# Merged layernorm and head projection, earlier small loads, and a moved rounding slot in a two-layer network

## What was changed

Four things. The loads of the small feed-forward weights are issued in the first block, after its constants, and not at the start of the feed-forward's block. Layernorm and `project_narrow` become one block; it no longer ends on its stores, the keys of the first group are asked for by SP ahead of the queries, and the next block waits for the stores where it needs them. In a round of the softmax both halves of the total stand ahead of the last R fill, and the inversion ahead of the last rounding. In the linear attention GpSimd spreads the queries of the first chunk in the block before, and keys are turned one tile later.

```diff
@@ Opening.issue_rest
         self.consts.issue(sp)
+        self.small.issue(sp)
@@ project_narrow, TensorE
-                for i in range(4):
-                    project(i)
+                def project_chunk(c):
+                    project(2 * c)
+                    project(2 * c + 1)
+
+                ln.tensor_start(pe)
+                ln.variance(pe, 0)
+                weights.wait(pe)
+                ln.tensor_rest(pe, lambda c: project_chunk(c) if c < 2 else None)
+                project_chunk(2)
                 for g in range(NC):
                     project_values(g)
-                for i in range(4, len(items)):
-                    project(i)
+                project_chunk(3)
@@ project_narrow, ScalarE
-                act.wait_ge(stored[0], 32)
-                tiles.load_keys(act, scratch, 0)
@@ project_narrow, SP
+                weights.issue(sp)
                 store(0)
                 store(1)
                 sp.wait_ge(stored[0], 32)
+                tiles.load_keys(sp, scratch, 0)
                 tiles.load_queries(sp, scratch, 0)
                 store(2)
                 store(3)
-                for c in range(1, NC):
-                    sp.wait_ge(stored[c], 32)
@@ softmax_over_heads, TensorE
                     for j in range(HALF):
+                        if j == HALF - 1 and g + 1 < GROUPS:
+                            sum_half(g + 1, 0)
+                            sum_half(g + 1, 1)
                         if g + 3 < GROUPS:
                             fill("R", g + 3, j)
-                        if j == 2 and g + 1 < GROUPS:
-                            sum_half(g + 1, 0)
-                    if g + 1 < GROUPS:
-                        sum_half(g + 1, 1)
@@ softmax_over_heads, ScalarE
-                    if g + 3 < GROUPS:
-                        for j in range(HALF):
+                    for j in range(HALF):
+                        if j == HALF - 1 and g + 1 < GROUPS:
+                            invert(g + 1)
+                        if g + 3 < GROUPS:
                             round_slot(g + 3, j)
-                    if g + 1 < GROUPS:
-                        invert(g + 1)
@@ GatedProjections.pool
+        pool.wait_ge(self.elu_done, 1)
+        for r in range(4):
+            nc.gpsimd.tensor_scalar(self.q_spread[:, :, r], self.q[:, chunk(0)].rearrange("p (t x) -> p t x", t=4),
+                                    self.w["head_cols"][:, r:r + 1], 0.0, ALU.mult, ALU.add).then_inc(self.first_spread, 1)
@@ linear_attention, TensorE
+                scores(0)
                 turn(0)
-                scores(0)
...
-                    if t % 4 == 1 and t // 4 + 1 < NC:
+                    if t % 4 == 2 and t // 4 + 1 < NC:
                         turn(t // 4 + 1)
@@ linear_attention, ScalarE
-                for r in range(4):
-                    spread_queries(0, r)
                 by_token(0)
...
-                        if t % 4 == 2:
+                        if t % 4 == 3:
                             by_token(c + 1)
```

More of the change, by code:

```diff
@@ L704, in __init__ @@
         self.v_cleared = s.sem("v_padded_cleared")
+        self.stored = [s.sem(f"chunk{c}_stored") for c in range(NC)]
     def rows(self, scratch, which, t, par):
@@ L724, in load_keys, with project_narrow @@
                               self.rows(scratch, 1, t, par)[:, :, tile(g % NT)]).then_inc(self.k_loaded[b], 16)
-def project_narrow(nc, n, wq, wk, wv, bq, bk, bv, tiles, scratch):
+def project_narrow(nc, norm, const, x, n, weights, tiles, scratch):
+    w, vec, bv = weights.tiles["hs_w"], weights.tiles["hs_vec"], weights.tiles["hs_v_b"]
+    wq, wk, wv = (w[:, tile(i)] for i in range(3))
+    bq, bk = vec[:, 0:1], vec[:, 1:2]
     with ExitStack() as stack:
@@ L731, in project_narrow @@
         rest = s.sb("rest", [P, 2, T])
+        acc = s.ps("acc", [P, 8, CW])
+        ln = LayerNorm(nc, norm, const, x, n, acc, NormTiles(s))
+        s.sb("below_exps", [P, 3 * CW])
         parts = s.sb("parts", [P, 2, PARTS, T], BF16)
-        acc = s.ps("acc", [P, 8, CW])
         projected = s.sem("projected")
@@ L740, in project_narrow @@
         v_read = s.sem("v_read")
-        stored = [s.sem(f"chunk{c}_stored") for c in range(NC)]
+        stored = tiles.stored
         items = [(w, c) for c in range(NC) for w in range(2)]
@@ L748, in project @@
                     w, c = items[i]
+                    ln.wait(pe, c)
                     if i >= 4:
@@ L754, in project_values @@
                 def project_values(g):
+                    if g == 0:
+                        ln.wait(pe, NC - 1)
                     for j in range(4):
@@ L784, in values @@
                                             bv[:, None, :].broadcast_to([P, 4, P]), ALU.add).then_inc(v_read, 1)
+                for c in range(3):
+                    ln.scale(dve, c)
+                weights.wait(dve)
                 for c in range(NC):
@@ L788, in _ @@
                     less_hi(2 * c + 1)
-                    if c:
+                    if c == 0:
+                        ln.scale(dve, 3)
+                    else:
                         values(c - 1)
@@ L810, in middle @@
                     nc.scalar.activation(parts[:, w, 1, chunk(c)], rest[:, w, chunk(c)], ACT.Copy).then_inc(mid_done, 1)
+                nc.scalar.preload_act_table_set("natural_log_exp_and_others")
+                ln.square(act, 0)
+                ln.square(act, 1)
+                ln.root(act, 0)
+                ln.square(act, 2)
+                ln.root(act, 1)
+                ln.square(act, 3)
+                ln.root(act, 2)
+                weights.wait(act)
                 for i in range(2):
                     high(i)
+                ln.root(act, 3)
                 for c in range(NC):
@@ L928, in _ @@
                 tiles.load_keys(sp, scratch, 2)
+                for c in range(1, NC):
+                    sp.wait_ge(tiles.stored[c], 32)
                 tiles.load_queries(sp, scratch, 1)
@@ L933, in _ @@
                         sp.wait_ge(k_loaded[g % K_BUFS], STACK * (g // K_BUFS + 1))
+                        if (g + K_BUFS) % 4 == 0 and g + K_BUFS < NT:
+                            sp.wait_ge(tiles.stored[(g + K_BUFS) // 4], 32)
                         tiles.load_keys(sp, scratch, g + K_BUFS)
@@ L1053, in exponentiate @@
                         act.wait_ge(accumulated, g - 1)
+                    if g == 0 and j == 0:
+                        for c in range(1, NC):
+                            act.wait_ge(tiles.stored[c], 32)
                     nc.scalar.activation(ex[:, g % 2, places(j)], slot[:, no % SLOTS], ACT.Exp,
@@ L1664, with __init__ @@
     ITEMS = [(m, c) for c in range(NC) for m in range(2)]
-    def __init__(self, nc, s, const, n, xg, w, vec, ps, before, hand, work):
+    def __init__(self, nc, s, const, n, xg, w, vec, ps, before, hand, work, q_spread):
+        self.q_spread = q_spread
+        self.first_spread = s.sem("first_queries_spread")
         self.nc, self.const, self.n, self.xg, self.w, self.vec, self.ps, self.before = nc, const, n, xg, w, vec, ps, before
@@ L1749, in pool @@
         pool.wait_ge(self.v_padded, 16)
+        pool.wait_ge(self.elu_done, 1)
+        for r in range(4):
+            nc.gpsimd.tensor_scalar(self.q_spread[:, :, r], self.q[:, chunk(0)].rearrange("p (t x) -> p t x", t=4),
+                                    self.w["head_cols"][:, r:r + 1], 0.0, ALU.mult, ALU.add).then_inc(self.first_spread, 1)
+        pool.wait_ge(self.first_spread, 4)
     def vector(self, dve):
@@ L1788, in vector, with linear_attention @@
             elu(i)
-def linear_attention(nc, const, x, q, k, v_ext, v_pad, w, vec):
+def linear_attention(nc, const, x, q, k, v_ext, v_pad, first_q_spread, w, vec):
     with ExitStack() as stack:
         s = Scope(nc, stack, "la")
-        q_spread = s.sb("q_spread", [P, NT, 4, P])
+        q_spread = s.sb("q_spread", [P, NT - 4, 4, P])
         k_tok = s.sb("k_by_token", [P, NT, P])
@@ L1820, in linear_attention, with spread_of @@
         added = s.sem("x_added")
+        def spread_of(t):
+            return first_q_spread[:, t] if t < 4 else q_spread[:, t - 4]
         with nc.Block(no_gpsimd_drain=True) as block:
@@ L1834, in scores @@
                 def scores(t):
-                    if t % 4 == 0:
-                        pe.wait_ge(spread, t + 4)
+                    if t % 4 == 0 and t:
+                        pe.wait_ge(spread, t)
                     if t:
@@ L1840, in scores @@
                         rows = slice(32 * j, 32 * j + 32)
-                        last = nc.tensor.matmul(qk[:, j], k[rows, tile(t)], q_spread[rows, t].rearrange("p r q -> p (r q)"),
+                        last = nc.tensor.matmul(qk[:, j], k[rows, tile(t)], spread_of(t)[rows].rearrange("p r q -> p (r q)"),
                                                 start=True, stop=True, tile_position=(32 * j, 0))
@@ L1894, in spread_queries @@
                 def spread_queries(c, r):
```

(18 more changed lines are left out.)

## The computation

```python
x = x + causal_attention(layernorm(x))        # 16 heads of 64
x = x + modulated_ffn(layernorm(x)); x = x + channel_attention(layernorm(x)); x = x + modulated_ffn(layernorm(x))
# attention with softmax over the heads, 16 heads of 8
q, k, v = (layernorm(x) @ W.T + b for W, b in ((Wq, bq), (Wk, bk), (Wv, bv)))   # reshaped to heads
scores = einsum('bqnd,bknd->bnqk', q, k) / sqrt(8)
attn = softmax(scores, axis=1)                # over n, the heads
x = x + einsum('bnqk,bknd->bqnd', attn, v) @ Wo.T + bo
x = x + mix_ffn(layernorm(x))
x = x + linear_attention(layernorm(x))        # cumulative k v state, gated q and k, elu + 1
x = x + mix_ffn(layernorm(x))
```

## The kernel as it stood

| what | value |
|---|---|
| median of 3 runs | 2572.57 us (2572.11 to 2574.88) |
| the profiled execution's own time | 2570.66 us |
| its span | 2568.8 us |
| PE busy | 2313.2 us (90%) |
| DVE busy | 1854.5 us (72%) |
| ACT busy | 1611.9 us (63%) |
| POOL busy | 1060.7 us (41%) |

### Profiler output for the unedited kernel

How to read it: one execution, slowest core, us unless ns; L and a number is a source line. 1 busy time by engine, 2 the same in 40 slices (tenths; PEclk the granted TensorE clock), 3 DMA queues, 4 the chain that set the end, 5 groups by cost and what they waited for, 6 DMA issues and landing times. The chain is left out here.

```text
span 2568.8 us, 34860 instructions
## 1 busy us (share of the span) xinstructions
PE 2313.2 (90%) x13619; PEld 871.5 (34%) x13619; DVE 1854.5 (72%) x1623; ACT 1611.9 (63%) x1968; POOL 1060.7 (41%) x420
## 2 busy tenths in 40 slices
PE   5999999999999998885899999999999999999788
PEld 2444444444444443442222222222222222222254
DVE  5564646465555550452899999999999999999666
ACT  2333343333333333444899999999999999997633
POOL 1676767677776765000133332323333232333200
PEclk7999999999999998997899999999999999999989
DMA  3010101000010101002101011110201111010000
GB/s 97 5 38 10 31 9 31 17 23 21 19 26 14 34 2 53 36 0 74 28 14 17 13 24 19 16 16 14 30 13 17 15 16 16 14 17 7 16 2 18
DMA packets 215602, 56.63 MB, mean 22 GB/s; under 512 B 197264, under 2 KB 209296, under 8 KB 215056
## 3 DMA queue, kind: packets, MB, share of 16 engines
q1 hardware_dynamic: 214576, 54.21, 10.6%
q10 hardware_dynamic: 864, 0.20, 0.0%
HBM read 29.05 MB, written 4.19 MB: 13 GB/s over the span
## 5 line engine op out<-in xcount | busy, mean ns | idle before, releaser
L912 POOL TENSOR_TENSOR hs_exps<-hs_exps,hs_r_total 128x2560 f32<-128x2560 f32 x64 | 361.7, 5651 | 838.1 <-ACT hs_r_total L1064 838.1
L563 ACT ACTIVATE aa_probs<-aa_slots_and_acc 128x1024 f32<-128x1024 f32 (+1 forms) x320 | 286.3, 895 | 516.6 <-PE aa_slots_and_acc L494 300.3
L591 POOL TENSOR_TENSOR aa_den<-aa_den,aa_probs 128x1024 f32<-128x1024 f32 (+3 forms) x264 | 532.9, 2019 | 98.0 <-ACT aa_probs L563 75.7
L1046 ACT ACTIVATE hs_rounded<-hs_slot 128x1024 bf16<-128x1024 f32 x512 | 488.2, 1070 | 17.1 <-PE hs_slot L969 17.0
L1054 ACT ACTIVATE hs_exps<-hs_slot 128x1024 f32<-128x1024 f32 x512 | 476.3, 1054 | 20.7 <-PE hs_slot L969 20.3
L1120 DVE TENSOR_TENSOR hs_exps<-hs_exps,hs_total 128x2048 f32<-128x2048 f32 (+1 forms) x192 | 393.5, 2104 | 26.2 <-ACT hs_total L1061 26.2
L658 DVE TENSOR_REDUCE aa_part_max<-aa_slots_and_acc 128x2 f32<-128x1024 f32 (+3 forms) x288 | 304.4, 1086 | 117.6 <-PE aa_slots_and_acc L469 74.7
L969 PE MATMUL hs_slot<-l1a_q_stack,l1a_k_tile 48*128 48x512 bf16 x2048 | 354.5, 388 | 21.5 <-DMA l1a_k_tile<-part_scratch 15.2
L961 PE MATMUL hs_slot<-hs_maxima,net_w_neg_ident_bf 128*128 128x512 bf16 x1024 | 287.5, 384 | 73.7 <-DVE hs_maxima L1100 73.7
L507 PE MATMUL aa_slots_and_acc<-aa_probs,aa_values 128*64 128x512 f32 (+3 forms) x1280 | 307.7, 560 | 0.0
L1108 DVE TENSOR_TENSOR hs_part_sums<-hs_exps 128x2048 f32<-128x2048 f32 x128 | 290.1, 2303 | 8.4 <-ACT hs_exps L1054 8.4
(11 more groups left out here) (238 smaller groups left out, 2418.5 us busy)
## 6 DMA issues: line engine op xcount, KB each, us to landing
aa_across_swapped<-aa_across SPq DMA_DIRECT2D x128, 128.0 KB, 2.3
l1a_k_tile<-part_scratch SPq DMA_DIRECT2D x756, 16.0 KB
l0b_w_ff_tw<-in_ff_tw SPq DMA_DIRECT2D x2, 2048.0 KB, 10.5
l1a_v_padded<-l1a_v_by_token SPq DMA_DIRECT2D x256, 16.0 KB, 2.0
part_scratch<-ph_parts SPq DMA_DIRECT2D x8, 384.0 KB, 3.4
l1a_q_stack<-part_scratch SPq DMA_DIRECT2D x48, 64.0 KB
first_w_trig<-in_trig SPq DMA_DIRECT2D x1, 2048.0 KB, 9.6
aa_weights<-in_aa_pairs SPq DMA_DIRECT2D x8, 192.0 KB, 2.3
```

The lines of the kernel that those rows point to most:

```text
L563: nc.scalar.activation(probs_of(step[2:])[:, :, a:], sl[:, :, a:], ACT.Exp, scale=1.0 / 8.0).then_inc(act_read, 1)
L591: nc.gpsimd.tensor_tensor(dst, dst, src, ALU.add).then_inc(added, 1)
L912: nc.gpsimd.tensor_tensor(e, e, rtot[:, None, :].broadcast_to([P, POOL_HEADS, CW]), ALU.mult).then_inc(pool_scaled, 1)
L1046: nc.scalar.activation(rounded[:, g % 2, places(j)], slot[:, no % SLOTS], ACT.Copy).then_inc(read, 1)
```

## Timing with the edit

The kernel now needs 0.65% less time.

The changed kernel takes 2557.95 us (2554.37 to 2558.36), against 2573.73 us for the kernel before in the same comparison (2572.11 to 2576.05). The ratio is 0.9935, with a 95% interval from 0.9922 to 0.9949: about 17 us faster by the ratio, 15.8 us by the medians. The prediction was 2580 us, slower. One execution of the whole change, run again for the experiments, took 8566.65 us in a slow state and is left out of every time given here.

The account below looks back on a forecast made before the run. The prediction took ScalarE's chain of inversion, fourth rounding and exponentials to delay every softmax round. Its terms, +24 - 12 - 2.5 - 4 + 2.5 = +8 us, gave 2580 us, range 2552 to 2592.

Parts of the forecast that it names:

- the delay of each round: Softmax rounds: fourth rounding between inversion and exponentials delays each by about 0.35 us, 22 us more over 63 rounds, up to 28.
- VectorE's lost wait: Softmax rounds: VectorE's 0.27 us of waiting for the inverse goes, but it only waits later, for exponentials.
- the four spreads: Linear attention: four query spreads, 2.56 us ahead of the first scores, move to GpSimd, 2.5 us less.
- TensorE's 15.17 us wait for keys: Head of the softmax stage: about 12 us of this idle time go, with layernorm merged, keys first, stores not awaited.
- The wait that the prediction named: First block: twelve early loads stand before the output weights that VectorE waits for, 2.5 us more.
- The feed-forward's 4 us: Feed-forward: the small weights' 2.9 us wait goes and their large followers start earlier, 4 us less.
- Stated rival: Softmax rounds: VectorE sets the length, so removing its 0.27 us wait gains 17 us, time 2540 us; chance of faster 0.27.

## Review

### Why the prediction was wrong

**What the change gained.** The kernel became about 17 us faster by three stages that stand outside the softmax's rounds. With the merged layernorm and head projection alone it took 2565.13 us against 2575.07 (ratio 0.9960), and with the linear attention's part alone 2568.54 us (0.9982). Early loading of the small weights shows about 2 us in the feed-forward stage of the traces and nothing in the total (0.9999, interval 0.9987 to 1.0011). The new order of a softmax round, for which the prediction charged 24 us, costs little: alone it gave 1.0024 (1.0014 to 1.0034), and with everything but the order the kernel was 0.9926 of before, beside 0.9932 for the whole change. Without that charge the prediction's own sum is -16 us, close to what was measured. That is partly luck, since its other terms were off in both directions, as told below.

**The step that failed: the delay of each round.** The prediction held that the fourth rounding, 0.92 us, now stands ahead of the exponentials, that 0.32 us of idle time and an inversion about 0.25 us earlier make up for part of it, and that 0.35 us are left in each of 63 rounds, 22 to 24 us in all. The mechanism is in the trace: ScalarE's chain does set the start of the exponentials after the change (their wait for TensorE fell from 20.7 to 6.0 us on the page), and VectorE's lost wait came back as a wait for exponentials (33.1 us), as forecast. The size of one term was off. The inversion (ScalarE's three activations that turn the total into its inverse) starts 0.53 us earlier, not 0.25: TensorE took 4.21 us for two half-totals with a slot fill between them (1727.82 to 1732.03), and takes 3.70 us for both back to back. The fill's 0.32 us go, and about 0.2 us of start and end of a matmul group are paid once less. The net price of the rounding, 0.57 us, was nearly what had been counted (0.92 - 0.32 = 0.60), though 0.32 us was the idle time of every second round; in the others it was 0.19 us. So 0.57 - 0.53 = 0.04 us of delay is left where 0.35 was forecast. Rounds before alternate at 17.97 us in the mean; with the new order alone they take 17.98 us, 0.8 us over 61 rounds. The last two add 1.5 us, 1.05 us of it in a last round at a granted clock of 0.91 instead of 1.00.

What the prediction also missed is what set the round before: a loop through both engines, 18.74 us from VectorE's scaling to the next round's exponentials and 17.21 us from the exponentials to the next scaling, two rounds in 35.95 us. After the change ScalarE and TensorE set it alone (2.59 us from the inversion to the exponentials, 15.39 us back), and VectorE has time left in each round. The new loop is as long as the old one by coincidence of these terms. A small difference of two terms near each other, multiplied by 63, was given as if it were known to a tenth.

**The linear attention: one of two gains was not counted.** The prediction had 2.5 us, for the four spreads of 2.56 us ahead of the first scores. The stage fell by 8.0 us between the traces of the kernels before and after, and by 6.0 us with this part alone. The spreads gave 2.4 us, as forecast: TensorE's idle time from the stage's opening matmul to the end of its first tile fell from 3.83 to 1.43 us. The later turn of the keys, for which the prediction counted nothing, gave 2.9 us: before, it stood behind a sum into x, idle for 1.27 us, at two of its three places, and the two stretches between the first three sums fell from 19.66 to 18.20 us each. The rest, 0.6 us with the part alone and 2 us more in the whole change's first trace, is clock: TensorE ran the same 91 matmuls of the first tile at a mean granted clock of 0.81 in that execution, of 0.57 with the part alone and of 0.53 before. The price that the prediction did not see is small: beside GpSimd's spreads two of VectorE's last operations took 0.91 and 1.09 us instead of 0.68, and the projections end 0.6 us later. The Trainium skill's page "SBUF — State Buffer", section "Who interferes with whom", says that a VectorE instruction with two SBUF inputs contends with a GpSimd instruction that reads SBUF; these operations have two, and the trace agrees for them, though an operation of the same kind between them took 0.68 us beside the same spreads.

**The head of the softmax stage: right sign, wrong place.** The prediction took 12 us out of TensorE's 15.17 us wait for keys, because keys are asked for first and stores are not awaited. The keys did come early: they land 11.4 us ahead of the first scores, where before they landed just ahead of them. But the wait stayed, 16.36 us after, now for the queries that are asked for behind the keys. From the first of their issues to the landing they take 13.0 us, as before, and they land at 1200.07, the first scores starting at 1200.21. What went are 8.7 us of work ahead of the wait (28.7 to 20.0 us); projections of the first chunks now run inside the layernorm and three block ends are gone, and how much each of the two gives was not measured. Net -7.5 us in that pair of traces, about -9.7 us as the mean of four executions with this part (33.7 to 36.4) and four without (43.9 to 45.5). Why the queries take 13.0 us to land was not tried.

**The first block lost little.** The prediction charged 2.5 us because VectorE waits for output weights that are issued behind the twelve early loads. With the early loads these weights land at 19.9 to 20.6 us, without them at 17.5 to 18.0 us. In the trace of the changed kernel VectorE's first product of that block follows its last layernorm product at once, as before:

```profile
19.45 0.69 DVE L140 TENSOR_TENSOR net_normed<-aa_slots_and_acc,first_rstd 128x512 f32<-128x512 f32 x1 [1.27 <-ACT first_rstd L124]
20.06 1.40 DVE L641 SCALAR_TENSOR_TENSOR aa_across<-aa_slots_and_acc,aa_bias,first_w_trig 128x512 f32<-128x512 f32 x2
```

So the weights had landed in time there. But the margin is small: of four traces with the early loads, two have no wait for these weights, one has 0.19 us (with the early loads alone), and one 1.67 us (with all but the new order):

```profile
20.66 1.41 DVE L641 SCALAR_TENSOR_TENSOR aa_across<-aa_slots_and_acc,aa_bias,first_w_trig 128x512 f32<-128x512 f32 x2 [1.67 <-DMA aa_out_weights<-in_aa_pairs]
```

The wait that the prediction named exists, and its 2.5 us were an overestimate. The feed-forward's 4 us were right against the traces of the kernels before and after (4.3) and too much against all eight (about 2).

**Stated rival.** That VectorE sets the round and the order gains 17 us is refuted too: the order alone made the kernel slower, by 4 to 9 us.

**What stays open.** The parts without the order, each alone, add up to -0.59%, and together they gave -0.74% (0.62 to 0.87%); the difference is within the intervals. Why the order alone costs 6 us in the total where its stage shows 2.9 us, about 1.3 us of it the order's whatever the clock, is not settled: its one trace is of its fastest execution.

### What to carry to other kernels

Where an edit delays and advances the same event, measure both from one common event over a whole loop, and give the difference the uncertainty of its terms times the number of rounds: here 0.28 us in one term was 18 us of forecast. A wait that an edit seems to remove may only change its name, so look for the work that gets shorter ahead of it. Read every moved line against the waits of its old place, also the small ones: the later turn of the keys was more than half of one gain, and its idle time stood in the trace before. Where rounds alternate between two lengths, look for a loop that closes only after two rounds, through two engines.

### What the runs showed of the hardware

Two executions of the same code differ by several us through TensorE's clock. The first block is the same in the kernel before and in those with only the order, only the merged head or only the linear attention changed, and it ended at 1013.3, 1015.0, 1018.9 and 1014.3 us. Between 60 and 80 us the granted clock was 1.00 in the kernel before:

```profile
60.00:80.00 20.00, 18.51 (x150) 10.13 (x150) 14.61 (x16) 8.85 (x11) 12.71 (x7) 1.00 0.17 41
```

and 0.83 in the execution with the merged head block alone, that is in part at 1.2 GHz, after the same instructions:

```profile
60.00:80.00 20.00, 17.61 (x129) 10.50 (x128) 14.98 (x16) 5.81 (x7) 8.54 (x5) 0.83 0.17 41
```

The Trainium skill's page "TensorE: Matmul & The Clock Gate", section "What's actually happening", says that the warm-up varies from run to run for one kernel; the traces agree, with 5.6 us between the earliest and the latest end of this block over these four executions. By the clock records of the traces TensorE stood at 1.2 GHz for 66, 70, 78 and 66 us of the block in them, in the order of the ends given. The four executions with early small loads ended it at 1008.5 to 1012.2 us, earlier than the other four, with 58 to 67 us at 1.2 GHz; the total with those loads alone shows no gain, so no effect of the loads on this block is claimed.

Back-to-back groups of matmuls also take less than their sum: two groups of four that last 1.98 us each with a slot fill between them took 3.70 us together (ends of matmuls are modelled in the profile).
